# One stationary matrix for the ragged end of both halves of a gated dense layer

### What does this kernel compute?

```python
def _layer(x, wqkv, qs, ksc, wo, lg, lb, w1, b1, w2, b2):
    ...
    x = x + o @ wo
    h = shift_token(x)
    mu = h.mean(-1, keepdims=True)
    var = h.var(-1, keepdims=True)
    h = (h - mu) / jnp.sqrt(var + 1e-05) * lg + lb
    h = h @ w1 + b1
    a, g = jnp.split(h, 2, axis=-1)
    h = a * jax.nn.gelu(g, approximate=False)
    x = x + h @ w2 + b2
    return x
```

### Which lines change?

For the last hidden tile, the weights of the 42 linear and of the 42 gate columns lie side by side in one matrix of 128 columns: linear in columns 0 to 63, gate in 64 to 127, each padded with zeros. One product fills `p_a` with both; ScalarE reads the gate from partitions 64 to 127 and writes its result to 0 to 63. VectorE and the second linear layer use 64 rows for this tile.

```diff
+FW = FFN // P
+FL = 64
...
-    return [(tag + "w1", [P, DK, 2, FM * P], src["w1"].rearrange("(k p) a n -> p k a n", p=P)),
+    return [(tag + "w1", [P, DK, 2, FW * P], src["w1"].rearrange("(k p) a n -> p k a n", p=P)), (tag + "w1l", [P, DK, P], rows(src["w1l"])),
...
+                        if m == FW:
+                            pe.wait_ge(s_hh, upto(i, FM, m - 1))
+                            for k in range(DK):
+                                ins = pe.matmul(p_a[m % 2][:, :], w1l[:, k, :], hn[:, k, :], start=(k == 0), stop=(k == DK - 1))
+                            ins.then_inc(s_a, 2)
+                            continue
                         for x, pp in enumerate((p_a, p_g)):
...
-                                ins = pe.matmul(p_w[n][:, :], w2[:, k, n * P:(n + 1) * P], hh[:, k, :], start=(k == 0), stop=(k == FM - 1))
+                                own = slice(0, FL if k == FW else P)
+                                ins = pe.matmul(p_w[n][:, :], w2[own, k, n * P:(n + 1) * P], hh[own, k, :], start=(k == 0), stop=(k == FM - 1))
...
-                        act.activation(ge[:, m % 2, :], p_g[m % 2][:, :], ACT.Gelu, bias=vec[:, FM + m:FM + m + 1]).then_inc(s_ge, 1)
+                        if m == FW:
+                            act.activation(ge[0:FL, m % 2, :], p_a[m % 2][FL:2 * FL, :], ACT.Gelu, bias=vec[FL:2 * FL, FM + m:FM + m + 1]).then_inc(s_ge, 1)
+                        else:
+                            act.activation(ge[:, m % 2, :], p_g[m % 2][:, :], ACT.Gelu, bias=vec[:, FM + m:FM + m + 1]).then_inc(s_ge, 1)
...
-                        dve.scalar_tensor_tensor(hh[:, m, :], p_a[m % 2][:, :], vec[:, m:m + 1], ge[:, m % 2, :], ALU.add,
+                        own = slice(0, FL if m == FW else P)
+                        dve.scalar_tensor_tensor(hh[own, m, :], p_a[m % 2][own, :], vec[own, m:m + 1], ge[own, m % 2, :], ALU.add,
                                                  ALU.mult).then_inc(s_hh, 1)
```

More of the change, by code:

```diff
@@ L2050, in mlp_stage @@
         s = Scope(nc, ctx, tag)
-        w1, w2, vec = (g[f"{tag}_{n}"] for n in ("w1", "w2", "vec"))
+        w1, w1l, w2, vec = (g[f"{tag}_{n}"] for n in ("w1", "w1l", "w2", "vec"))
         xc, sq, hn = (s.sb(n, [P, DK, NBL]) for n in ("xc", "sq", "hn"))
@@ L2374 @@
         h[f"local{l}_gam"] = np.stack([np.concatenate([a[f"L1_ffn_{x}_scale"][l]] * 2) for x in "qk"], 1)
-        w1 = np.zeros((D, 2, FM * P), f32)
-        w1[:, :, :FFN] = a["L1_ffn_w1"][l].reshape(D, 2, FFN)
+        w1 = a["L1_ffn_w1"][l].reshape(D, 2, FFN)
+        w1l = np.zeros((D, 2, FL), f32)
+        w1l[:, :, :FFN - FW * P] = w1[:, :, FW * P:]
+        w1 = w1[:, :, :FW * P]
         b1 = np.zeros((2, FM * P), f32)
         b1[:, :FFN] = a["L1_ffn_b1"][l].reshape(2, FFN)
+        b1[1, FW * P:] = np.roll(b1[1, FW * P:], FL)
         w2 = np.zeros((FM * P, D), f32)
         w2[:FFN] = a["L1_ffn_w2"][l]
-        h[f"mlp{l}_w1"], h[f"mlp{l}_w2"] = w1, w2
+        h[f"mlp{l}_w1"], h[f"mlp{l}_w1l"], h[f"mlp{l}_w2"] = w1, w1l.reshape(D, 2 * FL), w2
         h[f"mlp{l}_vec"] = np.concatenate([cols(b1[0]), cols(b1[1]), cols(a["L1_ffn_b2"][l]), cols(a["L1_ffn_ln_g"][l]),
```

### What did one profiled run look like?

How to read it: one execution, slowest core, us unless ns; L and a number is a source line. 1 busy time by engine, 2 the same in 40 slices (tenths; PEclk the granted TensorE clock), 3 DMA queues, 4 the chain that set the end, 5 groups by cost and what they waited for, 6 DMA issues and landing times. The chain is left out here.

```text
span 1008.6 us, 12258 instructions; the slowest of 8 cores (965.6 to 1008.6 us)
## 1 busy us (share of the span) xinstructions
PE 819.2 (81%) x4376; PEld 504.1 (50%) x4376; DVE 455.8 (45%) x1019; ACT 395.8 (39%) x844; POOL 98.8 (10%) x113
## 2 busy tenths in 40 slices
PE   4797389999976899878977383889977978999697
PEld 2383134443323777755545131556645655665464
DVE  1537556774223445653075534266642214455122
ACT  2320044446643333421232343566733325555231
POOL 0005000000000000000000000343300023222000
PEclk9965578889997899876999887899997877888787
DMA  7358900000030000001000070500000000000000
GB/s 217 105 146 149 248 12 3 1 2 3 1 126 1 1 1 1 1 2 42 1 1 1 24 227 4 174 2 1 1 1 1 0 1 1 1 1 1 1 1 26
DMA packets 29515, 38.55 MB, mean 38 GB/s; under 512 B 5080, under 2 KB 20056, under 8 KB 29328
## 3 DMA queue, kind: packets, MB, share of 16 engines
q1 hardware_dynamic: 29456, 37.78, 14.0%
HBM read 31.75 MB, written 5.92 MB: 37 GB/s over the span
## 5 line engine op out<-in xcount | busy, mean ns | idle before, releaser
L774 ACT ACTIVATE ca_pt<-ca_p_s 128x512 f32<-128x512 f32 (+3 forms) x192 | 79.7, 494 | 112.9 <-PE ca_p_s L686 94.7
L790 DVE TENSOR_REDUCE ca_mp<-ca_p 128x1 f32<-128x512 f32 (+3 forms) x152 | 80.5, 558 | 44.3 <-PE ca_p L664 22.0
L664 PE MATMUL ca_p<-ca_ks,ca_qs 96*128 96x512 bf16 (+3 forms) x152 | 56.5, 393 | 20.2 <-issue 14.2
L683 PE MATMUL ca_p_s<-ca_qs,ca_ks 99*128 99x512 bf16 (+3 forms) x192 | 55.8, 362 | 2.3 <-DMA ca_qs<-ca_mt 2.1
L1547 ACT ACTIVATE lo_pr<-lo_p_s,lo_nm 128x256 f32<-128x256 f32 x80 | 36.9, 473 | 35.8 <-DVE lo_nm L1615 35.8
L664 PEld LDWEIGHTS ca_p<-ca_ks,ca_qs 96*128 96x128 bf16 x152 | 15.7, 107 | 62.8 <-issue 32.6
L695 PE MATMUL ca_p_o<-ca_pt,ca_vg 128*32 128x512 f32 (+3 forms) x384 | 44.8, 542 | 0.7 <-DVE ca_osb L813 0.7
L1615 DVE TENSOR_REDUCE lo_nm<-lo_p_s 128x2 f32<-128x512 f32 x40 | 25.8, 686 | 33.6 <-PE lo_p_s L1430 33.5
L2171 DVE SCALAR_TENSOR_TENSOR ml_hh<-ml_p_a,g_ml_vec,ml_ge 128x320 f32<-128x320 f32 x24 | 13.2, 551 | 59.0 <-ACT ml_ge L2138 59.0
L1386 PE MATMUL lo_p_q<-lo_gx,g_lo_wq 128*128 128x128 f32 x176 | 27.2, 319 | 15.2 <-POOL lo_gx L1362 15.2
L2138 ACT ACTIVATE ml_ge<-ml_p_g,g_ml_vec 128x320 f32<-128x320 f32 x24 | 12.7, 527 | 64.4 <-PE ml_p_g L2102 64.4
(11 more groups left out here) (329 smaller groups left out, 1755.2 us busy)
## 6 DMA issues: line engine op xcount, KB each, us to landing
part_dram<-sp_part SPq DMA_DIRECT2D x12, 256.0 KB, 3.0
g_ml_w<-in_mlp_w_dram SPq DMA_DIRECT2D x2, 1536.0 KB, 14.2
ca_qs<-part_dram SPq DMA_DIRECT2D x18, 128.0 KB, 9.5
ca_ks<-part_dram SPq DMA_DIRECT2D x18, 128.0 KB, 10.0
v_dram<-sp_v SPq DMA_DIRECT2D x2, 1024.0 KB, 5.3
g_wmod<-in_wmod_dram SPq DMA_DIRECT2D x1, 1536.0 KB, 11.5
ca_vg<-v_dram SPq DMA_DIRECT2D x3, 512.0 KB, 12.7
g_tab<-in_tab_dram SPq DMA_DIRECT2D x1, 1536.0 KB, 12.1
```

Of the source, the lines that this page charges most:

```text
L664: ins = pe.matmul(bank[:, 0:c1 - c0], qs[r][0:R0, j, t * P:(t + 1) * P], ks[r][0:R0, j, c0:c1], start=True, stop=not diag)
L683: ins = pe.matmul(p_s[j][:, c0:512], ks[u][0:R0 + 3, j, kt * P:(kt + 1) * P], qs[u][0:R0 + 3, j, n * 512 + c0:(n + 1) * 512], start=True, ...
L774: act.activation(pt[:, st % 2, j, c0:512], p_s[j][:, c0:512], ACT.Exp).then_inc(s_ex, 1)
L790: dve.tensor_reduce(mp[:, t, c, j:j + 1], bank[:, 0:c1 - c0], AX_X, ALU.max).then_inc(s_mx[n % 2], 1)
```

### What were the times without the change?

| | before |
|---|---|
| median of 3 runs | 982.37 us |
| lowest, highest | 981.03, 1015.57 us |
| profiled execution, slowest core (span) | 1008.6 us |
| spans of the 8 cores in it | 965.6 to 1008.6 us |
| granted clock of the 8 cores in it | 0.839 to 0.899 |
| TensorE busy | 819.2 us (81%) |
| VectorE, ScalarE busy | 455.8, 395.8 us |

### What did the forecast say?

TensorE was taken to bound both dense stages. Removed products less the new wait gave 3.2 us at clock 0.81, 1.8 us at the higher; taking about 2.7 us between them gave 979.7 us, range 976.0 to 983.0.

### What happened to the run time?

The kernel needs nearly the same time, 0.45% more.

The changed kernel takes 984.4 us (median of 5 runs, 981.74 to 984.77) against 981.03 us for the kernel before (median of 5), run beside it. The ratio is 1.0045, with a 95% interval of 1.0026 to 1.0065, so 2.6 to 6.4 us were added where I had forecast 2.7 us less. The profiled execution of the changed kernel took 981.74 us, with spans of 975.7 to 979.9 us. One of the five executions of the kernel before, of 1015.57 us, is a slow one and is left out of the ratio (the other four have a median of 979.9 us), and so are, in all that follows, cores 2 to 5 of its profiled execution, whose clock was lowered in the last stages: core 0 is read in both kernels, and cores 1, 6 and 7 of before agree with it to 0.1 us in each of the last three stages.

A forecast was written before the change was run, and what follows sets the result against it.

The forecast's parts named there:

- TensorE is the bound in the dense stages: Both dense stages: TensorE always busy, ScalarE and VectorE waiting; one product fewer per block, 5.2 or 4.3 us over four blocks.
- A new wait for hidden tile 4: Start of second linear layer: TensorE waits for VectorE, 0.5 us a block at clock 0.81, about 0.64 at the higher.
- Taking the last hidden tile with 64 rows instead of 128: Last hidden tile in the dense stages: 64 rows shorten no record, smaller weight load is fetched stages ahead; no effect counted.
- What the change takes from TensorE shortens the dense stage: Dense stages: removed TensorE time shortens the stage unless another wait appears; net 3.2 us, or 1.8 at the higher clock.
- The strongest way to the other side: Pause before second linear layer, with signal, weight load and refill, 1.8 us a block: four blocks lose 2 us, 984.4 us.

### Why was the prediction wrong?

The measured outcome is a slowdown by 0.45% (0.26 to 0.65%), 4.4 us, to 984.4 us, where 979.7 us was forecast from 982.37, a gain of 2.7 us.

**The main cause is TensorE's granted clock in the window stage of layer 2 and what follows.** The change does not touch that stage. It took 111.4 us before, 10.2 us of them at the lower of the two clock levels (1.2 GHz), and 114.4 to 114.5 us after, 18.9 us of them at that level, on all 8 cores. Over the last three stages (the first dense stage, this window stage, the second dense stage) 3.1 us were added in the two profiles, inside the interval of the measured 4.4 us (2.6 to 6.4); where the other 1.3 us are, if they are real, is open. Two falls of the clock make up the 3.1 us. Times below are counted from the start of the first dense stage.

- The first dense stage's TensorE work now ends 0.5 us sooner, and the clock falls at 54.4 us, before the window stage begins, where it fell at 57.8 us, in that stage's first products. Those products run at the lower level from their start, 4.49 us instead of 3.50. With the changed kernel's clock kept up later on (by leaving out one 0.55 us store) the window stage took 112.4 us: this first fall is worth 1.0 us. That the earlier end of the work brings it is argued and not shown: in each of the five kernels with the merged product in the first dense stage that work ended at 51.7 to 52.3 us and the clock fell at 54.4 us, in the three without it at 52.8 us, with the fall at 57.8 us or later, and no run moved that end alone. The 64 rows are not needed for it, as it fell at 54.4 us with 128 rows everywhere too.
- That loss eats the 0.5 us of head start, and the end of the window stage comes 0.27 us late against the clock, whose last rise ahead of it is at 78.3 us in both kernels. TensorE had been busy 2.65 us of the last 4.3 us, and the clock fell at 163.6 us instead of 170.4. The stage's last products took 3.78 us instead of 2.05, the stage 2.1 us more (114.5 against 112.4 us), and the last dense stage, which starts at the lower level, 1.1 us more (60.7 us against 59.6 with the fall away).

The sum: -0.5 us in the first dense stage, +1.0 and +2.1 us in the window stage, -0.6 us by the merge in the last stage (60.2 to 59.6 us) and +1.1 us by its clock: 3.1 us.

That the moment decides over the late fall, and not the 64-row products, is shown from both sides. The changed kernel without VectorE's last store of 0.55 us in the first dense stage, all of TensorE's instructions kept (one output tile is then not stored), took 978.2 us beside 979.16 us for the kernel before, and the fall was gone. The variant with 128 rows everywhere took 979.16 us beside 979.75; with a VectorE operation of 0.55 us as a delay behind the first dense stage it took 981.74 us beside 979.16, and the fall was back, on six cores; two cores of that same execution escaped it and were 3.3 to 3.6 us faster in two stages. One place near the end of the window stage, the start of the last output product but one of its attention, can serve as a mark. In all eight kernels the clock falls at 163.6 us or sooner only where the mark comes at 159.13 us or later, and on no core where it comes at 159.02 us or sooner; between 159.13 and 159.17 us both occur. Counted from the clock's last rise ahead of it, the mark parts all cores without exception: none with 80.85 us or less has the late fall, and each with 80.87 us or more has it. (Two cores of one kernel, whose clock rose for the last time at 74.9 us, are left out of this count; they have no late fall.)

The Trainium skill (TensorE: Matmul & The Clock Gate, What's actually happening) says that the gate judges the engine's activity in windows that run freely and don't start with the kernel. By that rule, the level after a stretch with pauses depends on how the stretch lies to the windows, and these traces agree: identical instructions, 0.27 us apart against the clock, at two levels.

Point by point:

- *TensorE is the bound in the dense stages, and one product of 1.08 to 1.31 us goes from each block.* The product is right: at the higher clock it was 1.08 us. The price of 1.31 us was read from a core whose granted clock was 0.81 there. No core of the changed kernel had that clock in the last three stages, and there the merged product ran at the higher level in both layers (its 16 records all last 0.43 us on core 0), so the forecast that can be compared is the one at 1.08 us, a gain of 1.8 us in all.
- *A new wait for hidden tile 4, ahead of the second linear layer, gives back 0.5 us a block at a clock of 0.81 and 0.64 us at the higher clock.* Right in its mechanism, and a little large: at the higher clock the second linear layer began 0.44 us later than TensorE could, and its first records took 0.08 us more, 0.52 us.
- *Taking the last hidden tile with 64 rows instead of 128 shortens no record and weighs nothing.* The first half is right (0.43 us either way). The second half is one of the two steps that failed. Each switch between 128 and 64 rows keeps the next weight load from running ahead: 0.19 us a switch, 0.39 us for there and back. With 128 rows throughout, the first dense stage took 55.6 us instead of 56.2, 0.6 us for its three switches. The Trainium skill (TensorEngine Tiling, Key Properties) says that a change of tiling mode drains TensorE; the trace agrees, at 0.19 us for these float32 products. So the merge in itself left 0.5 us a layer (two blocks at 1.08 - 0.52 us, less three switches), 1.0 us in all, of the forecast 2.7 (at the higher clock 1.8).
- *What the change takes from TensorE shortens the dense stage, and the kernel's time is that of before less this sum.* This is the step that turned the sign. It put the stages behind at nothing, without a reason: their clock was taken as given and their durations were carried over. Rows at two clocks had been read, but only as two prices for the same product. The runs show 3.1 us more in the window stage in its place, and 1.1 us more in the last dense stage by its clock.
- *The strongest way to the other side was a pause of 1.8 us a block, at 984.4 us.* The time is the measured one by luck, as the reason is not: the pause is 0.52 us.
- The range of 976.0 to 983.0 us was drawn around a sum of product times. In eight kernels whose first dense stage differs by up to 1.1 us, the last three stages together took from 226.4 to 231.4 us on core 0. A range for a change of this size has to hold that.

### What carries over to other kernels?

Where TensorE's clock falls during a kernel, a gain of tenths of a microsecond ahead of a stretch with pauses can cost or give 2 to 4 us there. Compare the untouched stages by time and granted clock first, and try the same change with a harmless delay of half a microsecond before believing or dropping it. Don't narrow a float32 product to 64 rows between products of 128 rows when the padding is zeros anyway; here each switch cost 0.19 us and the narrow records saved nothing. And when a product is removed just ahead of a wait, reckon what the other engines need meanwhile: here they took back half of it.

### What did the runs show of the hardware that was not expected?

- Near the end of the window stage of the changed kernel the clock fell while TensorE had been busy for 2.65 of the last 4.3 us, with pauses of at most 0.9 us (0.88 us ahead of the transposes at 908.34, 0.78 us ahead of the attention's output products at 909.74). The same instructions with the same pauses kept the higher level in the kernel before.
- Cores that reached the norm stage ahead of the mixing stage at quite different times (541 to 567 us in the kernels before and changed) have equal stage times from there to the second dense stage of the same kernel, within about 0.1 us. The clock changes at the same places in them too: its last rise in the window stage lies 78.2 to 78.4 us behind the start of the first dense stage on every core of the eight kernels but two. What looked like chance in this stage repeated from core to core, except close to the line between two outcomes.
- A delay can shorten: one VectorE operation of 0.55 us added behind the first dense stage of the changed kernel made that stage 0.4 us longer and the two behind it 2.6 us shorter (115.5 and 57.1 us against 114.5 and 60.7), since the clock rose again at 170.4 us, ahead of the last dense stage's first products, instead of at 187.5 us.
- A switch from 128 to 64 contraction rows or back cost 0.19 us with these float32 products of 320 columns, though the records of either kind last 0.43 us.
